# Reordering VectorE's work in the attention units, projecting q one PSUM bank at a time, and a new order in the opening and in the passage to the FFN

## The diff under test

In the attention units VectorE does `unit` and `zmul` first, then the row statistics, both halves of the job, `wmul`, and `x2` last (before: statistics, `unit`, `zmul`, first half of the job, `wmul`, second half, and `x2` at the start of the next unit). The q projection writes all products of its first PSUM bank, then those of the second, and waits for `x2`'s first and third instruction separately. GpSimd normalizes a tile in the unit in which its statistics are made. In the opening jobs 0 and 1 are transposed while the last table is folded, the loads of jobs 4 to 7 no longer stand behind all the stores of the transposed jobs, the first unit has no job and the second has two. In the passage the last inverses, the first FFN products and their readers are put in another order, with other PSUM pairs. Blocks that only move a helper function are left out.

```diff
--- before.py
+++ after.py
@@ -181,6 +181,8 @@
     def jobs_of(i):
         if i < 0:
             return list(range(NPRE))
+        if i <= 1:
+            return [NPRE, NPRE + 1] if i == 1 else []
         return [NPRE + i] if NPRE + i < NW else []
 
 
@@ -229,17 +231,18 @@
 
 
     def jobs_k(i):
-        return {0: [0, 1], 1: [5]}.get(i, [])
+        return {0: [2, 3], 1: [5]}.get(i, [])
 
     def jobs_q(i):
-        return {0: [2, 3], 1: [6]}.get(i, [])
+        return {0: [4], 1: [6]}.get(i, [])
 
     def jobs_v(i):
-        return {0: [4], 1: [7]}.get(i, []) + (jobs_of(i - 1) if i >= 1 else [])
+        return {1: [7]}.get(i, []) + (jobs_of(i - 1) if i >= 1 else [])
 
 
     def flips():
         yield from (("a", ec) for ec in range(4))
+        yield from (("j", j) for j in range(2))
         yield from (("x", t) for t in range(2))
         for i in range(NT):
             yield from (("j", j) for j in jobs_k(i))
@@ -428,13 +431,13 @@
         silu(0, 0)
         ev_w(s, NT - 2)
         silu(0, 1)
+        silu(0, 2)
         ev_w(s, NT - 1)
-        silu(0, 2)
         silu(0, 3)
+        ev_fx(s, 1)
         silu(0, 4)
+        silu(0, 5)
         xnorm(s, 2)
-        silu(0, 5)
-        ev_fx(s, 1)
         for t in range(1, NT):
             silu(t, 0)
             if t > 1:
@@ -483,7 +486,7 @@
 
 
     def inv_dst(t):
-        return PSD if t == NT - 1 else P1
+        return P0 if t == NT - 2 else P1
 
     def x2(v, t):
         i = t % NXA
@@ -533,20 +536,16 @@
             v.wait_ge(s_dn, t + 1)
             v.tensor_tensor(xr[t % NX][:], xr[t % NX][:], PSN(t)[:], ALU.add).then_inc(s_res, 1)
 
-        x2(v, NT - 2)
-        hmul(v, 0, 1)
-        xquant_a(v, 1)
-        hmul(v, 0, 2)
+        hquant_a(0, 0)
         x2(v, NT - 1)
-        xquant_b(v, 1)
         hmul(v, 0, 3)
-        hquant_a(0, 0)
+        hquant_b(0, 0)
         hmul(v, 0, 4)
-        hquant_b(0, 0)
         xstats(v, 2)
+        hquant_a(0, 1)
         hmul(v, 0, 5)
-        hquant_a(0, 1)
         hquant_b(0, 1)
+        hmul(v, 1, 0)
         hquant_a(0, 2)
         hquant_b(0, 2)
         for t in range(1, NT):
@@ -554,7 +553,8 @@
                 tail(t - 2)
             if t + 1 < NT:
                 xquant_a(v, t + 1)
-            hmul(v, t, 0)
+            if t >= 2:
+                hmul(v, t, 0)
             if t + 1 < NT:
                 xquant_b(v, t + 1)
             hmul(v, t, 1)
@@ -580,7 +580,7 @@
 
     def PSF(n):
         t, j = divmod(n, NJ)
-        return (P0, P0, P1, P0, PSD, P1)[j] if t == 0 else PSU(7 * (t - 1) + j)
+        return (P0, P1, PSD, P0, PSD, P1)[j] if t == 0 else PSU(7 * (t - 1) + j)
 
     def PSN(t):
         return PSU(7 * t + 6) if t < NT - 1 else PSU(7 * (NT - 1))
@@ -607,11 +607,12 @@
             if j == 0:
                 pe.wait_ge(s_ev, NT)
             elif j == 2:
-                pe.wait_ge(s_x2, 3 * (NT - 1))
+                pe.wait_ge(s_w, 4 * (NT - 1) + 2)
             elif j == 4:
-                pe.wait_ge(s_x2, 3 * NT)
+                pe.wait_ge(s_h, 3)
             else:
-                pe.wait_ge(s_h, (0, 1, 0, 2, 0, 3)[j])
+
+                pe.wait_ge(s_x2, 3 * (NT - 2 + j // 2))
         else:
             pair_free(pe, 7 * (t - 1) + j)
         for kk in range(8):
@@ -649,7 +650,6 @@
 
         gu(pe, 0, 4)
         gu(pe, 0, 5)
-        fx(1)
         for t in range(1, NT):
             gu(pe, t, 0)
             if t > 1:
@@ -729,10 +729,14 @@
         qload(2)
         qload(3)
         xload(3)
-        for j in range(4):
+        qload(4)
+        qload(5)
+        qstore(0)
+        qload(6)
+        qstore(1)
+        qload(7)
+        for j in range(2, 5):
             qstore(j)
-            qload(j + 4)
-        qstore(4)
         prev = []
         for i in range(NT + 1):
             if 1 <= i and i + 3 < NT:
@@ -813,11 +817,10 @@
         for j in range(5):
             wq_scale(j)
         for i in range(NT + 2):
-            if 1 <= i and i + 1 < NT:
-                normx(i + 1)
             if i >= 3:
                 xstore(g, i - 3)
             if i == NT - 1:
+                stats2(g, 1)
 
                 g.wait_ge(s_k, NT)
                 wu_load(g, 0)
@@ -827,17 +830,16 @@
                 wu_load(g, 3)
             if i < NT:
                 usum(i)
+            if i + 2 < NT:
+                ln_scale(i + 2)
+                normx(i + 2)
             if i == 0:
                 for j in range(5, NPRE):
                     wq_scale(j)
-            if i + 2 < NT:
-                ln_scale(i + 2)
             for j in jobs_of(i):
                 wq_scale(j)
             if i == PRO:
                 stats2(g, 0)
-            if i == NT - 1:
-                stats2(g, 1)
             if i == NT:
                 g.wait_ge(s_v, NT)
                 wu_load(g, 4)
...
@@ -880,6 +863,29 @@
                     s.wait_ge(s_qst[r], 16 * nst(j, r))
                 dst = qT[r][:, 0:wid // 128, :]
             unflip(s, ("j", j), dst, wid // 128)
+
+        for ec in range(4):
+            s.dma_start(mfs[ec][:], h_mf[ec * 128:(ec + 1) * 128, :]).then_inc(s_mf[ec], 16)
+        s.wait_ge(s_const, len(ACT_CONSTS) + 1)
+        for ec in range(4):
+            s.wait_ge(s_ang, 2 * ec + 2)
+            s.activation(F16b[:, ec * D:(ec + 1) * D], angb[ec % 2][:], ACT.Sin).then_inc(s_sin, 1)
+        for n in range(24):
+            evac_g(n)
+            if n == 19:
+                ev_j(0)
+            if n == 21:
+                ev_j(1)
+            if n == 7:
+                for ec in range(4):
+                    unflip(s, ("a", ec), A16[:].rearrange("p (k n) -> p k n", k=8)
+                           [:, :, ec * 128:(ec + 1) * 128], 8)
+        s.wait_ge(s_g, 24)
+
+        def ev_x(t):
+            if t >= 2:
+                s.wait_ge(s_v, t - 1)
+            unflip(s, ("x", t), xlnT[t % 2][:], 8)
 
         ev_x(0)
         ev_x(1)
@@ -893,6 +899,8 @@
                 ev_j(j)
             if i >= 2:
                 ev_w(s, i - 2)
+            if i == NT - 1:
+                xnorm(s, 1)
             s.wait_ge(s_q, i + 1)
             s.copy(fkq[r][:, 1, :], P1[:]).then_inc(s_eq, 1)
             for j in jobs_q(i):
@@ -908,6 +916,8 @@
             if i >= 2:
                 s.wait_ge(s_z, 4 * (i - 1))
             s.copy(fv[r][:], P0[:]).then_inc(s_ev, 1)
+            if i == NT - 1:
+                ev_fx(s, 0)
             u = uu[:, :, 0:513]
             s.wait_ge(s_ua, i + 1)
             s.activation(u, u, ACT.Ln).then_inc(s_ch, 1)
@@ -921,11 +931,8 @@
             s.activation(nn[:, :, 0:513], u, ACT.Exp, scale=-1.0).then_inc(s_ch, 1)
             for j in jobs_v(i):
                 ev_j(j)
-            if i == NT - 1:
-                ev_fx(s, 0)
             if i == PRO:
                 xnorm(s, 0)
-        xnorm(s, 1)
         ffn_scalar(s)
 
     def vector(v):
@@ -1004,6 +1011,8 @@
         for j in range(NPRE):
             wq_a(j)
             wq_b(j)
+            if j == 4:
+                lnstat(2)
 
         def unit(t):
             r = t % 2
@@ -1053,31 +1062,37 @@
             v.tensor_tensor(w_[:, 513:1024], wx[:, 1:512], wx[:, 513:1024],
                             ALU.subtract).then_inc(s_w, 1)
 
-        for i in range(NT + 1):
-            if i >= 3:
-                x2(v, i - 3)
-            if i + 2 < NT:
-                lnstat(i + 2)
+        for i in range(NT):
             if i >= 1:
                 unit(i - 1)
                 zmul(i - 1)
-            if i == NT:
-                hmul(v, 0, 0)
-            js = jobs_of(i)
-            for j in js:
+            if 1 <= i and i + 2 < NT:
+                lnstat(i + 2)
+            for j in jobs_of(i):
                 wq_a(j)
+                wq_b(j)
             if i == PRO + 1:
                 xquant_a(v, 0)
+            if i == NT - 1:
+                xquant_a(v, 1)
             if i >= 1:
                 wmul(i - 1)
-            for j in js:
-                wq_b(j)
+            if i >= 2:
+                x2(v, i - 2)
             if i == PRO:
                 xstats(v, 0)
             if i == PRO + 1:
                 xquant_b(v, 0)
-            if i == NT - 1:
                 xstats(v, 1)
+
+        unit(NT - 1)
+        zmul(NT - 1)
+        hmul(v, 0, 0)
+        wmul(NT - 1)
+        hmul(v, 0, 1)
+        x2(v, NT - 2)
+        hmul(v, 0, 2)
+        xquant_b(v, 1)
         ffn_vector(v)
 
     def tensor(pe):
...
@@ -1120,6 +1139,10 @@
             for c in range(4):
                 mm = fold(2, c, m, PSG(16 + m))
             mm.then_inc(s_gpe, 1)
+            if m == 3:
+                fj(0)
+            if m == 5:
+                fj(1)
 
         def fx_row(t):
             pe.wait_ge(s_xln, t + 1)
...
@@ -1142,6 +1161,21 @@
                         G16[kn][:, kk * D + hh * 512: kk * D + (hh + 1) * 512],
                         start=(kk == 0), stop=(kk == 7))
             mm.then_inc(sem, 1)
+
+
+        def proj_q(t):
```

(44 more changed lines are left out.)

## The program it belongs to

```python
# layer norm, then attention by FFT along the model axis (D = 1024, S = 2048, B = 32)
q, k, v = (einsum('bsd,ed->bse', layernorm(x), W) for W in (Wq, Wk, Wv))
fk = rfft(k); fk = fk / (abs(fk) + EPS)
fq = rfft(q); fq = fq / (abs(fq) + EPS)
fkv = cumsum(fk * rfft(v), axis=-2)          # running sum over the sequence
x = x + layernorm(x) + irfft(fkv * conj(fq))
# layer norm, then an FFN of 1024 -> 2816 -> 1024 whose operands are quantized
# to FP4 (E2M1) values with one scale per 16 elements
h = silu(fp4(y) @ fp4(w_gate).T) * (fp4(y) @ fp4(w_up).T)     # y = layernorm(x)
x = x + y_ffn                                 # y_ffn = fp4(h) @ fp4(w_down).T
```

## The kernel as it stood

| | |
|---|---|
| time, median of 3 runs | 3081.8 us (the lowest 3081.28) |
| the profiled execution | 3080.51 us, span 3079.0 us |
| busy, whole span | PE 95%, DVE 85%, ACT 43%, POOL 21% |
| 400 to 600 us (attention) | PE 184.72 us, DVE 183.13, ACT 151.39, POOL 107.71 |
| 1100 to 2000 us (FFN) | PE 877.10 us, DVE 758.38, ACT 245.53, POOL 53.34 |
| granted TensorE clock | 0.96 in 0 to 100 us, 0.90 in 100 to 200 us, 1.00 in 200 to 1060 us |

### Its profile

How to read it: one execution, slowest core, us unless ns; L and a number is a source line. 1 busy time by engine, 2 the same in 40 slices (tenths; PEclk the granted TensorE clock), 3 DMA queues, 4 the chain that set the end, 5 groups by cost and what they waited for, 6 DMA issues and landing times.

```text
span 3079.0 us, 50586 instructions; the slowest of 8 cores (3073.5 to 3079.0 us)
## 1 busy us (share of the span) xinstructions
PE 2918.1 (95%) x16488; PEld 1470.2 (48%) x16488; DVE 2611.3 (85%) x3898; ACT 1314.8 (43%) x1447; POOL 654.5 (21%) x787
## 2 busy tenths in 40 slices
PE   6699999999999979999999999999999999999998
PEld 2344444444444434555555555555555555555554
DVE  7699999999998878888888888888888888888885
ACT  4577777777777732222222222222222222222221
POOL 1455555555555410000000000000000000000000
PEclk9899999999999989999999999999999999999999
DMA  7333322223333250010010101010010101010100
GB/s 233 100 121 120 121 98 102 103 102 108 114 116 110 98 202 31 28 42 35 35 42 28 42 28 42 28 42 35 35 41 29 42 28 42 29 42 28 42 28 21
DMA packets 98130, 208.85 MB, mean 68 GB/s; under 512 B 51664, under 2 KB 51664, under 8 KB 96848
## 3 DMA queue, kind: packets, MB, share of 16 engines
q1 hardware_dynamic: 77568, 125.91, 12.8%
q0 software_dynamic: 19728, 78.65, 6.6%
q10 hardware_dynamic: 576, 1.05, 0.1%
HBM read 126.94 MB, written 78.64 MB: 67 GB/s over the span
## 4 chain that ended last, share of the span: by engine, by line
PE 67%; DVE 20%; issue 9%; ACT 1%; DVEq 1%; DMA 1%; POOL 1%; SPq 0%; POOLq 0%; ACTq 0%
PE ps L636 13%; PE ps L618 13%; PE ps L621 13%; PE psd L636 6%; PE psd L621 6%; PE psd L618 6%; PE pst L278 4%; PE ps L1140 3%; DVE x L496 3%; DVE w L1048 2%; DVE qbm L967 2%; DVE qn L975 2%; DVE x L502 1%; DVE kq L1015 1%; DVE z L1033 1%
## 5 line engine op out<-in xcount | busy, mean ns | idle before, releaser
L618 PE MATMUL ps<-wgT,xqT 128*128 128x512 f16 (+1 forms) x2056 | 729.2, 363 | 16.9 <-ACT xqT L285 14.5
L621 PE MATMUL ps<-wuT_sb,xqT 128*128 128x512 f16 (+1 forms) x2056 | 727.9, 363 | 0.0
L285 ACT COPY hqT<-pst 128x1024 f16<-128x1024 f16 (+1 forms) x192 | 180.3, 939 | 565.3 <-PE pst L278 565.1
L636 PE MATMUL ps<-wdT_sb,hqT 128*128 128x512 f16 x1892 | 417.1, 380 | 1.1 <-ACT hqT L285 1.1
L420 ACT ACTIVATE sil<-ps 128x512 f32<-128x512 f32 (+1 forms) x257 | 144.3, 562 | 534.8 <-PE ps L621 533.9
L618 PE MATMUL psd<-wgT,xqT 128*128 128x512 f16 (+1 forms) x1016 | 359.2, 361 | 0.9 <-DVE x L502 0.9
L621 PE MATMUL psd<-wuT_sb,xqT 128*128 128x512 f16 (+1 forms) x1016 | 359.2, 361 | 0.0
L371 POOL DMA_DIRECT2D out<-xr x64 | 40.2, 628 | 1311.1 <-DVE xr L534 1289.0
L618 PEld LDWEIGHTS ps<-wgT,xqT 128*128 128x128 f16 x2056 | 201.7, 98 | 214.8 <-issue 20.9
L1140 PE MATMUL ps<-g_q,xlnT 128*128 128x512 f16 x1024 | 232.6, 380 | 72.5 <-DVE x L502 72.5
L621 PEld LDWEIGHTS ps<-wuT_sb,xqT 128*128 128x128 f16 x2056 | 201.7, 98 | 197.0 <-issue 3.0
(11 more groups left out here) (128 smaller groups left out, 4671.6 us busy)
## 6 DMA issues: line engine op xcount, KB each, us to landing
x<-x SPq DMA_DIRECT2D x64, 512.0 KB, 6.4
x2spill<-x POOLq DMA_DIRECT2D x64, 512.0 KB, 4.2
xr<-x2spill SPq DMA_DIRECT2D x64, 512.0 KB, 3.2
out<-xr POOLq DMA_DIRECT2D x64, 512.0 KB, 3.0
qraw<-wu SPq DMA_DIRECT2D x22, 512.0 KB, 5.9
qraw<-wg SPq DMA_DIRECT2D x22, 512.0 KB, 3.6
qraw<-wd SPq DMA_DIRECT2D x16, 512.0 KB, 6.5
wuT<-qT SPq DMA_DIRECT2D x22, 256.0 KB, 4.7
```

The costliest lines, as they stand in the source:

```text
L285: s.copy(dst, PST[n % 2][:, 0:nblk * 128].rearrange("p (k n) -> p k n", k=nblk)).then_inc(s_te, 1)
L618: pe.matmul(PSF(n)[:, 0:w], xqT[r][:, kk, :], WgT[:, kk * DFF + o: kk * DFF + o + w], start=(kk == 0), stop=(kk == 7))
L621: mm = pe.matmul(PSF(n)[:, 512:512 + w], xqT[r][:, kk, :], WuT[:, 8 * o + kk * w: 8 * o + (kk + 1) * w], start=(kk == 0), stop=(kk == 7))
L636: mm = pe.matmul(PSN(t)[:, hh * 512:(hh + 1) * 512], hqT[r][:, gk, :], WdT[:, gk * D + hh * 512: gk * D + (hh + 1) * 512], start=(gk == 0) ...
```

## A guess before measuring

The prediction took VectorE to bound attention and TensorE the unchanged FFN. From 3082 us it added 108 us (1.9 us net in 57 units) and took off 18 us for opening and passage: 3172 us, range 3050 to 3205 us.

## Timing with the edit

The edit cost 5.3% of the run time.

The changed kernel takes 1.0528 times the time of the kernel before (95% interval 1.0497 to 1.0559): 3244.23 us against 3081.18 us for the lowest run of each. Both kernels have slower executions at a lower granted clock, which are left out of these figures; the profiled execution of after is one of them (cores 2 and 3 took 3300 us, 6 and 7 3261), so its rows are read on core 0, whose span of 3241.8 us is that of the fast ones (core 0 of before: 3077.8 us).

A forecast was written before the change was run, and what follows sets the result against it.

The forecast's parts named there:

- VectorE sets the pace, TensorE's wait before q is worth nothing: Attention: VectorE is almost never idle, 15.60 us per unit; freeing TensorE's 1.18 us wait before q alone buys nothing.
- VectorE's new order saves about 0.2 us per unit: Attention units: the reordering saves only VectorE's short wait for the running sum, about 0.2 us in 57 units.
- q bank by bank brings the sum ahead of the division, about 2.1 us per unit: Attention units: earlier q moves GpSimd's sum from 10.5 to about 9.0 us after L496; VectorE loses about 2.1 us.
- The loss per unit: 1.9 us net: Attention units: about 2.1 us lost less about 0.2 us saved, times 57 units, 108 us.
- About 10 us from the opening: Opening: loads no longer queue behind transposed stores, where VectorE idled 12.52 us; about 10 us saved.
- About 8 us from the passage and the end: End of attention and passage to the FFN: about 8 us saved; the FFN itself does not change.
- The other side: Attention: sum not ahead of the division or stopping it briefly; unit 0.2 us shorter, near 3055 us; within 2%: 0.42.
- The rival: Attention, from a follow-up: TensorE's lower clock, 0.90 against 1.00, lengthens the unit, VectorE follows; 3225 to 3255 us; no chance given.

## Review

### Why the prediction was right in direction and too small

**What happened.** The attention unit grew from 15.6 to 18.7 us on average (51 units before and 43 after in the same 800 us) because VectorE and GpSimd shut each other out. VectorE's work is the same, but its instructions last longer when GpSimd runs a large operation at that moment: the division of a weight block 2222 ns on average instead of 1226, the first rounding 940 instead of 420, the small scale instruction 547 instead of 195, the short products behind the running sum 1251 and 773 instead of 416 and 430. VectorE waited for no other engine in these 43 units. Attention took 172 us more, the rest 9 us less.

**The main cause is VectorE's new order, above all the place of the two roundings.** Before, the two products that read the running sum from PSUM (1.22 us each) came straight behind the division, and GpSimd's 2.3 us sum of squares ran beside them without harm. With nothing but the roundings moved to that place, the kernel before took 1.0545 times its time (some 1.044 on the cores with a granted clock of 0.97), against 1.0528 for the whole change: the sum gets in as the division ends, and the next rounding takes 2.38 us instead of 0.43. With VectorE's whole new order and nothing else it took 1.0521. With the order and the q projection put back, and all else of the change kept, the time was that of before (1.0002). With the sum cut to 8 columns, the changed kernel lost 0.9 instead of 5.3 per cent, which shows that the meetings with GpSimd are the cause and the sum the larger part of them (what follows the sum moved too, so the share is not exact).

**The rule behind it.** The runs show which instructions meet: a division that starts 0.34 us behind the sum takes 3.08 us instead of 1.23, a sum that starts behind the division takes 2.99 us instead of 2.34, the rounding that follows 2.38 us instead of 0.43, and the products from PSUM kept 1215 ns while normalization and scaling ran beside them. The Trainium skill, page "SBUF — State Buffer", section "Who interferes with whom", states that a VectorE instruction with two SBUF inputs contends with a GpSimd instruction that reads SBUF, that one in a mode that uses both port pairs contends with GpSimd too, and that whoever issues first has the shared pair for the whole instruction. The Trainium skill also states there that a VectorE instruction with at most one SBUF input, outside those modes, does not contend. The traces agree with both, by the figures just given.

**Step by step.**

- *VectorE sets the pace, TensorE's wait before q is worth nothing.* Right: TensorE's wait could be shortened, and q bank by bank alone made the kernel slower by 2.0%.
- *VectorE's new order saves about 0.2 us per unit.* This step failed in its mechanism: the order alone, q untouched, cost 5.2%, 2.7 us per unit in the trace. The prediction had noted that the PSUM products shield the sum, but looked only at when the sum moves, not at what the new order puts behind the division.
- *q bank by bank brings the sum ahead of the division, about 2.1 us per unit.* Right as a mechanism, wrong as the main cause. Alone it cost 62 us, not 108; the scale instruction took 1706 ns on average instead of 195. (The scale instruction starts 9.19 us behind the residual's first instruction in the row before, not 9.15.) In the changed kernel the sum started 9.0 us behind that instruction, as forecast, mostly where the 16 q products ran at full speed (3.6 us, 10 of 42 units); behind slower ones it came 9.8 to 10.7 us after it. In 23 units it met the division, in 8 the scale instruction, and in 11, behind the division, a rounding that only the new order puts there.
- *The loss per unit: 1.9 us net.* This was the term that was mis-sized; about 3.0 us was measured. The part due to the sum was near the forecast 2.1 us: scale, division and first rounding grew by 0.35 + 1.00 + 0.52 = 1.87 us. That is partly luck, as the 11 units with the rounding came another way. Missing were the second rounding and the short products, which met GpSimd's next two operations, normalization and scaling: 0.13 + 0.84 + 0.34 = 1.31 us. In all 3.18 us instead of 2.1: over the 57 units of the forecast some 62 of the 72 us between 3172 us and the 3244 us measured. The rest is about what the opening did not give.
- *About 10 us from the opening.* Wrong: the first residual instruction came at 151.3 us instead of 150.0, and with the attention units put back still at 148.8. VectorE's 12.52 us wait for a load turned into a 9.16 us wait for GpSimd, whose program has other work ahead of the job's scaling.
- *About 8 us from the passage and the end.* Right in size: the profile shows 9.3 us less from the first FFN product on. With the attention units put back the slowest core gained nothing (1.0002), but the cores with a granted clock above 0.99 ended some 9 us sooner (3065.6 to 3069.4 us against 3073.5 to 3079.0), and on the core read 11.1 us were saved from the first FFN product on.
- *The other side: the sum comes late or blocks only briefly.* It did not come about: a sum just behind the division is no escape when a rounding, not a product from PSUM, follows. With the roundings alone moved, the sum was covered again only in the 21 units where it came behind both of them.

**The rival.** TensorE's granted clock in the attention units fell from a mean of 1.00 (2.4 GHz) to one of 0.90, between its two levels. It is not the main cause: in the changed kernel VectorE did not wait for TensorE there, and units whose q products ran at full speed were 18.1 us long, 2.5 us longer than before; those with slower ones were 18.9. The lower clock mainly decides which instruction the sum meets. Where the roundings alone were moved, VectorE did wait for the running sum, 25.0 us in 45 units, and how much of that kernel's loss is TensorE's clock was not separated; its units at full clock were 18.75 us long, all with the rounding held up.

### What to carry to other kernels

When VectorE is the limit, list for each large GpSimd operation which VectorE instructions can run beside it: in these runs those that read PSUM kept their length, and so did the reciprocal, while those with both operands in SBUF, the 16-bit roundings and the small scale instruction waited for up to the whole GpSimd operation. Two 0.42 us instructions in the wrong place cost 4 to 5% here; before anything that shifts either engine (an earlier projection too), read from the timeline which one starts first, and follow GpSimd's next operations as well, not the first alone.

### What was not expected

- The gap of about 0.1 us between two dependent VectorE instructions is enough to lose the turn: with the roundings moved, the division ended at 612.96 us, the sum, shown from 612.12 us, had been waiting for it, and the rounding, begun at 613.06 us, ended only at 615.44 us. In that unit's short products the two engines again took turns: scaling, product, normalization, product.
- An instruction on 64 columns suffers as much as one on 1024: the scale instruction went from 0.20 to 2.22 us. The reciprocal does not: with q bank by bank alone, one that began at 261.99 us took its usual 0.55 us though the sum had been running since 261.87 us, and the division behind it took 2.64 us.
- TensorE's speed joined in: with the statistics alone moved, 16 q products behind a pause of 2.86 us took 5.30 us, and 3.61 us behind one of 1.15 us. That moves the next sum, so that delayed and undelayed units can alternate, as they do with the roundings alone moved. What sets the speed is not shown: with q bank by bank alone, a pause of 1.34 us stood before q products of 3.61 us and before others of 5.30 us.
